# Six couples of embeddings transposed by VectorE and ScalarE instead of TensorE, in an eight-core recommender kernel

## The chip, the cores and the metric

The kernel runs on the 8 cores of one Trainium2 chip. Each core takes 256 of the 2048 samples and needs nothing from the others. The time of a run is that of its slowest core, in microseconds (us); several runs are given by their median.

## The reference

Forty fields are looked up in forty tables of 64-wide rows, every pair of fields is joined by a matrix of its own (64x64) into one number, and a small tower follows:

```python
e = jnp.stack([tbl_f[ids[:, f]] for f in range(40)], axis=1)     # [2048, 40, 64]
p, q = e[:, rowidx], e[:, colidx]                                # the 780 pairs of fields
z = jnp.einsum('bie,fie,bif->bi', p, param, q)                   # written out in short
h = jnp.concatenate([z, dense_ctx], axis=1)                      # 780 + 16 columns
h = jnp.maximum(h @ W_top1 + b_top1, 0.0)                        # 512
h = jnp.maximum(h @ W_top2 + b_top2, 0.0)                        # 256
y = h @ W_top3                                                   # 1
```

All of it is float32.

## The kernel before

Two fields make a couple; there are 20 couples, F = 0 to 19. The bilinear matmuls want a couple with its 2 x 64 embedding components on the 128 partitions and the 256 samples along the row. That is `pT[:, F, :]`. The first four couples come out in this shape from one-hot matmuls. The other sixteen are gathered by GpSimd's queue (line 278), one indirect DMA for each field and block of 128 samples. A gather leaves the samples on the partitions, in `stage`, two blocks of 128x128 for each couple. So each of these couples is **turned**: TensorE transposes its two blocks into a PSUM bank (`turn_couple`, line 455), and ScalarE copies the bank into `pT` (`take_couple`, line 326).

The pairs are done in 100 **halves**, h = 0 to 99. A half goes through three engines:

- `bilinear(h)` (line 479): TensorE multiplies pair matrices with couples into a slot of PSUM called `T`. There are three slots. A half needs the couples up to `NEEDS[h]`, and waits for them on `p_ready`. It also waits until VectorE has read the half three before it.
- The product (line 421): VectorE multiplies the slot with the other field of each pair, out of `pT`, into `prod`.
- `reduce(b)` (line 493): TensorE sums the products of a batch b (two halves) over the partitions into the bank `z`. Two batches are reduced together, after every fourth half: after half 4k+5 come batches 2k and 2k+1, whose products are those of halves 4k to 4k+3.

So TensorE's program has a fixed period of four halves and two reductions. Where the turn of a couple stands in it is set by a table. `FIRST_HALF[F]` is the first half that needs couple F, and the turn follows a few halves ahead of it:

```python
for F in range(COUPLES):
    TURN_AFTER.setdefault(max(-1, FIRST_HALF[F] - 1 - (EARLY_LEAD if F < LATE_FROM else LEAD)), []).append(F)
```

With `LEAD` = 2, couples 14 to 19, which are first needed by halves 45, 52, 60, 68, 76 and 85, are turned after halves 42, 49, 57, 65, 73 and 82. Counted in periods, halves 42 and 82 are the first of the four (4k+2), and halves 49, 57, 65 and 73 are the last (4k+5), behind the reductions. The last couple's second field is copied once more, to the place `OVER` in `pT` (line 328), which half 95 is the first to need.

Each engine runs its program in the order in which it is written, and waits at semaphores. GpSimd spaces its gathers with small additions (line 287). After the halves come the tower's matmuls (lines 518, 558 and 564) with ScalarE's ReLUs.

Of the kernel before, what the change touches and what calls it, by code (L numbers as in the profile page):

```python
# [12 lines left out]
P = 128  # L13
FIELDS, E = 40, 64
COUPLES = FIELDS // 2
# [9 lines left out]
LOOKED_COUPLES = [0, 1, 2, 3]  # L25
# [13 lines left out]
AHEAD = 5  # L39
# [47 lines left out]
NEEDS = [max(max(m, j // 2) for tiles in units_of(h) for m, j in tiles) for h in range(HALVES)]  # L87
FIRST_HALF = [min(h for h in range(HALVES) if NEEDS[h] >= F) for F in range(COUPLES)]
OVER = COUPLES
TURN_AFTER = {}  # L90
for F in range(COUPLES):
    TURN_AFTER.setdefault(max(-1, FIRST_HALF[F] - 1 - (EARLY_LEAD if F < LATE_FROM else LEAD)), []).append(F)


def build(B, CTX, table_rows, H1, H2):
# [5 lines left out]
    BLOCKS = B // P  # L101
# [6 lines left out]
    GATHERED_COUPLES = [F for F in range(COUPLES) if F not in LOOKED_COUPLES]  # L108
# [14 lines left out]
    with ctx:  # L123
        def sb(name, shape, dt=F32):
            return ctx.enter_context(nc.sbuf_tensor(name, shape, dt))
# [4 lines left out]
        def sem(name):  # L130
            return ctx.enter_context(nc.semaphore(name))
# [15 lines left out]
        onehot = sb("onehot", [P, ONEHOTS, 2 * B])  # L147
        stage = sb("stage", [P, len(GATHERED_COUPLES), BLOCKS, 2, E])
        pT = sb("pT", [P, COUPLES + 1, B])
        w = sb("w", [P, W_RING, WCOLS])  # L150
        prod = sb("prod", [P, PROD_RING, 2, 2, UNITS_PER_HALF, B])
        zs = sb("zs", [P, GROUPS, UNIT])
# [31 lines left out]
        def turned_values(F):  # L184

            if F not in LOOKED_COUPLES:
                return turn[:, :]
            bank, slot = divmod(LOOKED_COUPLES.index(F), 2)
            return T_slot(1 + slot)[:, UNIT * bank:UNIT * bank + B]
# [24 lines left out]
        gathered = [sem(f"gathered{i}") for i in range(len(GATHERED_COUPLES))]  # L214
        turned = sem("turned")
        p_ready = sem("p_ready")
        w_loaded = [sem(f"w_loaded{i}") for i in range(W_RING // BATCHES_PER_LOAD)]
        T_ready = sem("T_ready")
        prod_ready = sem("prod_ready")
# [47 lines left out]
        @block.gpsimd  # L267
        def _(pool):
            pool.memset(space[:, 0, :], 0.0).then_inc(space_cleared, 1)
            pool.wait_ge(space_cleared, 1)  # L270
            pool.wait_ge(ids_loaded, 16)
            for n, F in enumerate(GATHERED_COUPLES):
                if n >= AHEAD:
                    pool.wait_ge(turned, n - AHEAD + 1)
                for c in range(BLOCKS):
                    for x in range(2):
                        f = 2 * F + x
                        pool.indirect_dma_start(  # L278
                            out=stage[:, n, c, x, :], out_offset=None, in_=tables[f][:, :],
                            in_offset=bass.IndirectOffsetOnAxis(ap=idx[:, c, ORDER[f]:ORDER[f] + 1], axis=0),  # L280
                        ).then_inc(gathered[n], 16)
                        k = 2 * BLOCKS * n + 2 * c + x
                        if k < UNSPACED:
                            continue
                        if k > UNSPACED:
                            pool.wait_ge(spaced, k - UNSPACED)  # L286
                        pool.tensor_tensor(space[:, 1, :], space[:, 0, :], space[:, 0, :], ALU.add  # L287
                                           ).then_inc(spaced, 1)

        @block.scalar  # L290
        def _(act):
            act.dma_start(looked_ids[0:P:32, :], looked_ids_in).then_inc(looked_ids_loaded, 16)
            act.dma_start(row_of[:, :], row_of_in).then_inc(row_of_loaded, 16)

            def take_spread(n):

                act.wait_ge(ids_spread, n + 1)
                act.copy(ids_everywhere[0:SLICE_ROWS, n, :], spread[n][0:SLICE_ROWS, :]).then_inc(spread_taken, 1)

            def make_onehots(n):  # L300


                act.wait_ge(spread_taken, n + 1)
                shared = range(SHARED - 1, SLICES, SHARED)
                for k, t in enumerate(shared):
                    i = SLICES * n + t
                    if n:
                        act.wait_ge(act_onehot_made, i // SHARED - len(shared) + 1)
                    act.activation(distance[0:SLICE_ROWS, k, :],  # L309
                                   ids_everywhere[0:SLICE_ROWS, n, :],  # L310
                                   ACT.Abs, bias=row_of[:, t:t + 1], scale=-1.0).then_inc(distance_made, 1)
                for k, t in enumerate(shared):
                    i = SLICES * n + t
                    act.wait_ge(distance_made, i // SHARED + 1)
                    if i >= ONEHOTS:
                        act.wait_ge(onehot_used, (i - ONEHOTS) // SHARED + 1)
                    act.activation(onehot[0:SLICE_ROWS, i % ONEHOTS, :], distance[0:SLICE_ROWS, k, :],  # L317
                                   ACT.Relu, bias=ones[0:SLICE_ROWS, 0:1], scale=-1.0).then_inc(act_onehot_made, 1)

            def take_couple(F):  # L320

                if F in LOOKED_COUPLES:
                    act.wait_ge(onehot_used, SLICES // SHARED * (LOOKED_COUPLES.index(F) + 1))
                else:
                    act.wait_ge(turned, GATHERED_COUPLES.index(F) + 1)
                act.copy(pT[:, F, :], turned_values(F)).then_inc(p_ready, 1)  # L326
                if F == COUPLES - 1:
                    act.copy(pT[0:E, OVER, :], turned_values(F)[E:P, :]).then_inc(p_ready, 1)

            def take_z(g):  # L330

                act.wait_ge(reduced, min(SLOTS * (g + 1), BATCHES))
                cols = UNIT if g < FULL_GROUPS else B
                act.copy(zs[:, g, 0:cols], z[:, 0:cols]).then_inc(z_taken, 1)  # L334

            act.wait_ge(ones_ready, 1)
            act.activation(started[:, :], ones[:, 0:1], ACT.Relu)
            act.wait_ge(looked_ids_loaded, 16)
            for n in (1, 3):
                act.copy(ids_as_floats[32 * n:32 * n + 1, :], looked_ids[32 * n:32 * n + 1, :]  # L340
                         ).then_inc(act_floats_made, 1)
            take_spread(0)
            act.wait_ge(row_of_loaded, 16)
            make_onehots(0)
            take_spread(1)

            act.wait_ge(tables_loaded[0], 64)
            act.dma_start(consts[:, :], consts_in).then_inc(consts_loaded, 16)
            act.dma_start(ctx_t[:, :], ctx_in).then_inc(ctx_loaded, 16)
            for n, F in enumerate(LOOKED_COUPLES):  # L350
                if n + 2 < len(LOOKED_COUPLES):
                    take_spread(n + 2)
                if n + 1 < len(LOOKED_COUPLES):
                    make_onehots(n + 1)
                take_couple(F)
            for h in range(-1, HALVES):
                for b in reduced_after(h):
                    if (b + 1) % SLOTS == 0:
                        take_z(b // SLOTS)
                for F in TURN_AFTER.get(h, ()):  # L360
                    if F not in LOOKED_COUPLES:
                        take_couple(F)
            take_z(GROUPS - 1)
            act.wait_ge(tower_loaded, 32)
            for m in range(M1):

                act.wait_ge(h1_summed, m + 1 + (m + 1) % 2)
                act.activation(h1[:, m, :], h1_sums[:, B * m:B * (m + 1)], ACT.Relu,
                               bias=b1[:, m:m + 1]).then_inc(h1_ready, 1)
            for m in range(M2):  # L370
                act.wait_ge(h2_summed, m + 1)
                act.activation(h2[:, m, :], h2_sums[m], ACT.Relu,  # L372
                               bias=b2[:, m:m + 1]).then_inc(h2_ready, 1)
            act.wait_ge(y_summed, 1)
            act.copy(y_sb[:, :], y_sums).then_inc(y_ready, 1)  # L375

        @block.vector
        def _(dve):
# [37 lines left out]
            for h in range(HALVES):  # L416
                b, half = divmod(h, 2)
                dve.wait_ge(T_ready, h + 1)
                if half == 0 and b >= PROD_RING:
                    dve.wait_ge(reduced, b - PROD_RING + 1)  # L420
                dve.tensor_tensor(prod[:, b % PROD_RING, half, :, :, :],  # L421
                                  T_slot(h).rearrange("p (t v n) -> p t v n", t=2, v=UNITS_PER_HALF),
                                  couples_of(h), ALU.mult).then_inc(prod_ready, 1)

        @block.tensor
        def _(pe):
# [212 lines left out]
```

## Time and profile before

| | |
|---|---|
| median of 3 runs | 193.48 us (193.34 to 194.34) |
| the profiled run | 193.47 us, of which the slowest core's span is 191.9 us |
| spans of the 8 cores | 190.7 to 191.9 us |
| granted clock of TensorE | 1.0 of full speed (2.4 GHz) in all slices |
| busy share of the span | TensorE 97%, VectorE 68%, GpSimd 49%, ScalarE 14% |

The profile is that of one execution on its slowest core, here core 3. What lies between the span and the run's time, 1.6 us, is start and end outside the program's instructions. A busy share says how long an engine had work, not whether the end of the kernel hung on it; for that one reads the chain of work that ended last, and the waits. In the rows PE is TensorE's matmuls, PEld its loading of weights, DVE is VectorE, ACT is ScalarE and POOL is GpSimd; L421 is line 421 of the kernel before.

### The profile page before, as it was taken

How to read it: one execution, taken by the hardware profiler on the slowest of the kernel's cores; microseconds unless marked ns; L12 is line 12 of the kernel's file. 1: busy time of each engine (PE TensorE's matmuls, PEld its weight loads, DVE VectorE, ACT ScalarE, POOL GpSimd, SP SyncE). 2: the span in 40 equal slices, each digit the busy share in tenths (PEclk: the TensorE clock that was granted, in tenths of full speed). 3: DMA queues.
4: the chain of work that ended last, by engine and by line, in shares of the span. 5: the costliest groups of instructions: out<-in, count | busy, mean ns of one | idle time of the engine just before them, and what ended most of it. 6: DMA issues, size and time to landing. Idle time of an engine off the chain costs nothing.

```text
span 191.9 us, 3962 instructions; the slowest of 8 cores (190.7 to 191.9 us)
## 1 busy us (share of the span) xinstructions
PE 185.3 (97%) x1470; PEld 115.9 (60%) x1470; DVE 130.8 (68%) x129; ACT 27.2 (14%) x56; POOL 94.9 (49%) x130
## 2 busy tenths in 40 slices
PE   6998999999997999999999999999999999999995
PEld 5466775566544655466555576555666555587682
DVE  2599286976677677977779877779877779850000
ACT  4869410000000001000000000100001000010032
POOL 2888888998888888988888800000000000000000
PEclk9999999999999999999999999999999999999999
DMA  5894156224441454668543223332033300000000
GB/s 79 234 285 153 21 162 204 66 87 133 130 119 35 130 180 138 187 230 268 160 132 86 75 103 113 109 108 77 37 111 113 109 0 3 0 0 3 0 0 0
DMA packets 8654, 20.05 MB, mean 105 GB/s; under 512 B 2239, under 2 KB 2384, under 8 KB 8636
## 3 DMA queue, kind: packets, MB, share of 16 engines
q1 hardware_dynamic: 6274, 17.56, 28.4%
q0 software_dynamic: 2048, 2.10, 6.0%
q8 instruction: 12, 0.20, 0.5%
q10 hardware_dynamic: 314, 0.14, 0.3%
q14 instruction: 6, 0.05, 0.1%
HBM read 19.80 MB, written 0.00 MB: 103 GB/s over the span
## 4 chain that ended last, share of the span: by engine, by line
PE 67%; POOL 24%; DMA 4%; issue 3%; ACT 0%; POOLq 0%; ACTq 0%
PE T L479 37%; PE z L493 18%; POOL stage L278 16%; POOL space L287 8%; PE T L518 7%; DMA stage<-tbl,idx 3%; PE turn L455 2%; PE T L558 2%; PE z L500 1%; DMA idx<-ids 1%; PE T L564 1%; PE z L505 0%; ACT h L372 0%; POOLq L286 0%; ACT y_sb L375 0%
## 5 line engine op out<-in xcount | busy, mean ns | idle before, releaser
L421 DVE TENSOR_TENSOR prod<-T,pT 128x1024 f32<-128x1024 f32 x100 | 115.9, 1218 | 35.5 <-PE T L479 29.7
L479 PE MATMUL T<-pT,w 64*128 64x256 f32 x800 | 97.5, 388 | 0.0
L479 PEld LDWEIGHTS T<-pT,w 64*128 64x128 f32 x800 | 74.2, 186 | 27.9 <-issue 21.8
L278 POOL DMA_INDIRECT stage<-tbl,idx x64 | 61.8, 965 | 12.9 <-POOL space L287 9.2
L493 PE MATMUL z<-prod,consts_sb 128*32 128x512 f32 x384 | 46.2, 598 | 0.0
L287 POOL TENSOR_TENSOR space<-space 128x200 f32<-128x200 f32 x61 | 32.7, 536 | 1.1
L493 PEld LDWEIGHTS z<-prod,consts_sb 128*32 128x32 f32 x384 | 10.0, 109 | 22.3 <-issue 22.3
L326 ACT COPY pT<-turn 128x256 f32<-128x256 f32 x16 | 6.0, 372 | 101.0 <-PE turn L455 83.1
L441 PE MATMUL T<-onehot,looked_tables 125*64 125x256 f32 x128 | 15.0, 382 | 1.4 <-ACT onehot L317 0.7
L389 DVE TENSOR_SCALAR onehot<-ids_everywhere,row_of_sb 125x512 f32<-125x512 f32 x24 | 13.5, 637 | 2.2 <-issue 2.2
L441 PEld LDWEIGHTS T<-onehot,looked_tables 125*64 125x64 f32 x128 | 10.4, 136 | 5.9 <-issue 3.6
L518 PE MATMUL T<-zs,w_sb 128*128 128x256 f32 x56 | 12.6, 383 | 0.0
L518 PEld LDWEIGHTS T<-zs,w_sb 128*128 128x128 f32 x56 | 10.5, 190 | 2.1 <-issue 0.7
L334 ACT COPY zs<-z 128x512 f32<-128x512 f32 (+1 forms) x4 | 2.1, 532 | 46.9 <-PE z L493 35.9
L455 PEld LDWEIGHTS turn<-consts_sb,stage 128*128 128x128 f32 x32 | 3.2, 140 | 9.0 <-issue 9.0
L455 PE MATMUL turn<-consts_sb,stage 128*128 128x128 f32 x32 | 7.0, 300 | 1.1 <-DMA stage<-tbl,idx 1.1
L528 PE MATMUL T<-zeros 128*128 128x256 f32 x12 | 4.9, 569 | 1.7 <-DVE zeros L406 1.7
L309 ACT ACTIVATE distance<-ids_everywhere,row_of_sb 125x512 f32<-125x512 f32 x8 | 5.4, 722 | 0.1
L317 ACT ACTIVATE onehot<-distance,ones 125x512 f32<-125x512 f32 x8 | 5.3, 712 | 0.0
L528 PEld LDWEIGHTS T<-zeros 128*128 128x128 f32 x12 | 3.2, 283 | 2.5 <-issue 1.9
L558 PE MATMUL T<-h,w_sb 128*128 128x256 f32 x16 | 3.7, 384 | 0.0
L558 PEld LDWEIGHTS T<-h,w_sb 128*128 128x128 f32 x16 | 3.0, 190 | 0.6 <-issue 0.2
(32 smaller groups left out, 19.0 us busy)
## 6 DMA issues: line engine op xcount, KB each, us to landing
w<-param SPq DMA_DIRECT2D x25, 512.0 KB
looked_tables<-tbl SPq DMA_DIRECT2D x8, 224.0 KB
w_sb<-w SPq DMA_DIRECT2D x7, 256.0 KB
stage<-tbl,idx POOLq DMA_INDIRECT x64
w_sb<-w SPq DMA_DIRECT2D x1, 512.0 KB
looked_tables<-tbl SPq DMA_DIRECT2D x8, 26.0 KB
consts_sb<-consts ACTq DMA_DIRECT2D x1, 111.0 KB
idx<-ids SPq DMA_DIRECT2D x1, 40.0 KB, 2.0
```

The source lines that it names most:

```text
L278: pool.indirect_dma_start(out=stage[:, n, c, x, :], out_offset=None, in_=tables[f][:, :], in_offset=bass.IndirectOffsetOnAxis(ap=idx[:, c, ...
L287: pool.tensor_tensor(space[:, 1, :], space[:, 0, :], space[:, 0, :], ALU.add).then_inc(spaced, 1)
L326: act.copy(pT[:, F, :], turned_values(F)).then_inc(p_ready, 1)
L389: dve.tensor_scalar(onehot[0:SLICE_ROWS, i % ONEHOTS, :], ids_everywhere[0:SLICE_ROWS, n, :], row_of[:, t:t + 1], None, ALU.is_equal).then ...
L421: dve.tensor_tensor(prod[:, b % PROD_RING, half, :, :, :], T_slot(h).rearrange("p (t v n) -> p t v n", t=2, v=UNITS_PER_HALF), couples_of( ...
L441: mm = pe.matmul(turned_values(F)[E * x:E * (x + 1), :], looked_tables[0:SLICE_ROWS, 2 * n + x, t, :], onehot[0:SLICE_ROWS, i % ONEHOTS, B ...
L455: mm = pe.transpose(turn[:, P * c:P * (c + 1)], stage[:, n, c, :, :].rearrange("p x e -> p (x e)"), ident)
L479: mm = pe.matmul(T_slot(h)[:, UNIT * t + B * v:UNIT * t + B * (v + 1)], w[rows, b % W_RING, cols], pT[rows, couple, :], start=True, stop=True)
L493: mm = pe.matmul(z[32 * v:32 * v + 32, :].rearrange("p (t n) -> p t n", t=2), sel(s), prod[:, b % PROD_RING, half, :, u, :], start=(s == 0 ...
L518: mm = pe.matmul(h1_sums[:, B * m:B * (m + 1)], w1[:, k, P * m:P * (m + 1)], zs[:, g, B * t:B * (t + 1)], start=(k == 0 and B * m % UNIT = ...
L528: pe.matmul(T_slot(1)[:, 0:B], zeros[:, 0:P], zeros[:, :], start=True, stop=True)
L558: mm = pe.matmul(h2_sums[m], w2[:, k, P * m:P * (m + 1)], h1[:, k, :], start=(k == 0), stop=(k == M1 - 1))
```

## The change

Couples 14 to 19 are no longer turned by TensorE. VectorE transposes a couple's whole 128x256 piece of `stage` in one instruction that turns each square of 32x32 within itself, into a new tile `squares` with room for two couples. The squares then still stand in the wrong places: a square of row block r and column block a belongs in row block a and column block r. ScalarE moves them, with 16 copies per couple. Each copy takes 32 partitions and the two sample blocks at once (32 x 2 x 32 elements). The sixteenth copy raises `p_ready`. Both steps stand after half `FIRST_HALF[F] - 6`, that is after halves 39, 46, 54, 62, 70 and 79.

```diff
+BLOCKS_FROM, BLOCKS_LEAD, SQUARE = 14, 5, 32
+BLOCKS_AFTER = {FIRST_HALF[F] - 1 - BLOCKS_LEAD: F for F in range(BLOCKS_FROM, COUPLES)}
 TURN_AFTER = {}
-for F in range(COUPLES):
+for F in range(BLOCKS_FROM):
     TURN_AFTER.setdefault(max(-1, FIRST_HALF[F] - 1 - (EARLY_LEAD if F < LATE_FROM else LEAD)), []).append(F)
...
         pT = sb("pT", [P, COUPLES + 1, B])
+        squares = sb("squares", [P, 2, BLOCKS, P])
...
             for n, F in enumerate(GATHERED_COUPLES):
                 if n >= AHEAD:
-                    pool.wait_ge(turned, n - AHEAD + 1)
+                    pool.wait_ge(turned, min(n - AHEAD + 1, BLOCKS_FROM - len(LOOKED_COUPLES)))
...
+            def place_squares(F):
+
+                act.wait_ge(squares_turned, F - BLOCKS_FROM + 1)
+                places = pT[:, F, :].rearrange("p (c r n) -> p c r n", c=BLOCKS, n=SQUARE)
+                for a in range(P // SQUARE):
+                    for r in range(P // SQUARE):
+                        placed = act.copy(places[SQUARE * a:SQUARE * (a + 1), :, r, :],
+                                          squares[SQUARE * r:SQUARE * (r + 1), F % 2, :,
+                                                  SQUARE * a:SQUARE * (a + 1)])
+                placed.then_inc(p_ready, 1)
                 if F == COUPLES - 1:
-                    act.copy(pT[0:E, OVER, :], turned_values(F)[E:P, :]).then_inc(p_ready, 1)
+                    act.wait_ge(p_ready, COUPLES)
+                    act.copy(pT[0:E, OVER, :], pT[E:P, F, :]).then_inc(p_ready, 1)
...
                 for F in TURN_AFTER.get(h, ()):
                     if F not in LOOKED_COUPLES:
                         take_couple(F)
+                if h in BLOCKS_AFTER:
+                    place_squares(BLOCKS_AFTER[h])
...
                                   couples_of(h), ALU.mult).then_inc(prod_ready, 1)
+                if h in BLOCKS_AFTER:
+                    F = BLOCKS_AFTER[h]
+                    dve.wait_ge(gathered[GATHERED_COUPLES.index(F)], 16 * 2 * BLOCKS)
+                    if F - BLOCKS_FROM >= 2:
+
+                        dve.wait_ge(p_ready, F - 1)
+                    dve.transpose(squares[:, F % 2, :, :].rearrange("p c f -> p (c f)"),
+                                  stage[:, GATHERED_COUPLES.index(F), :, :, :].rearrange("p c x e -> p (c x e)")
+                                  ).then_inc(squares_turned, 1)
```

On TensorE, around couple 15, which half 52 needs first. Before, the turn stands behind the reductions that follow half 49; the rows are the second reduction, the turn, and halves 50, 51 and 52 (four matmuls each):

```order
L493 MATMUL z<-prod,consts_sb 32x512 [waits prod_ready]
L493 MATMUL z<-prod,consts_sb 32x512 x3
L455 MATMUL turn<-consts_sb,stage 128x128 [waits p_ready,gathered11]
L455 MATMUL turn<-consts_sb,stage 128x128
L479 MATMUL T<-pT,w 128x256 [waits prod_ready]
L479 MATMUL T<-pT,w 128x256 x3
L479 MATMUL T<-pT,w 128x256 [waits prod_ready]
L479 MATMUL T<-pT,w 128x256 x3
L479 MATMUL T<-pT,w 128x256 [waits w_loaded3,prod_ready,p_ready]
```

The same place of the change:

```order
L522 MATMUL z<-prod,consts_sb 32x512 [waits prod_ready]
L522 MATMUL z<-prod,consts_sb 32x512 x3
L508 MATMUL T<-pT,w 128x256 [waits prod_ready]
L508 MATMUL T<-pT,w 128x256 x3
L508 MATMUL T<-pT,w 128x256 [waits prod_ready]
L508 MATMUL T<-pT,w 128x256 x3
L508 MATMUL T<-pT,w 128x256 [waits w_loaded3,prod_ready,p_ready]
```

The two transposes are gone; half 52 still waits for the couple on `p_ready`. On ScalarE, from the last couples that it takes from the bank `turn` to the end of the couples, before:

```order
L326 COPY pT<-turn 128x256 [waits turned] x9
L334 COPY zs<-z 128x512 [waits reduced]
L326 COPY pT<-turn 128x256 [waits turned] x4
L334 COPY zs<-z 128x512 [waits reduced]
L326 COPY pT<-turn 128x256 [waits turned] x3
L328 COPY pT<-turn 64x256
L334 COPY zs<-z 128x512 [waits reduced]
```

And in the change, through couples 16 to 19:

```order
L340 COPY pT<-squares 32x2x32 [waits squares_turned]
L340 COPY pT<-squares 32x2x32 x15
L340 COPY pT<-squares 32x2x32 [waits squares_turned]
L340 COPY pT<-squares 32x2x32 x15
L352 COPY zs<-z 128x512 [waits reduced]
L340 COPY pT<-squares 32x2x32 [waits squares_turned]
L340 COPY pT<-squares 32x2x32 x15
L340 COPY pT<-squares 32x2x32 [waits squares_turned]
L340 COPY pT<-squares 32x2x32 x15
L346 COPY pT<-pT 64x256 [waits p_ready]
L352 COPY zs<-z 128x512 [waits reduced]
```

One copy of 128x256 for each couple has become sixteen of 32x2x32. On VectorE the products of all halves stood in one row (100 in a run); in the change they are parted by the transposes, here from the one-hots to the third of the six:

```order
L409 TENSOR_SCALAR onehot<-ids_everywhere,row_of_sb 125x512 x24
L441 TENSOR_TENSOR prod<-T,pT 128x1024 x40
L450 STREAM_TRANSPOSE squares<-stage 128x256
L441 TENSOR_TENSOR prod<-T,pT 128x1024 x7
L450 STREAM_TRANSPOSE squares<-stage 128x256
L441 TENSOR_TENSOR prod<-T,pT 128x1024 x8
L450 STREAM_TRANSPOSE squares<-stage 128x256
```

The first transpose stands behind the product of half 39, the next behind that of half 46.

## Rows read from the trace of the kernel before

**Rows 1.** The page: busy time of each engine, share of the span, instructions.

```profile
PE 185.3 (97%) x1470; PEld 115.9 (60%) x1470; DVE 130.8 (68%) x129; ACT 27.2 (14%) x56; POOL 94.9 (49%) x130
```

**Rows 2.** The chain that ended last, in order: start us, us, what.

```profile
55.07 5.25 DMA stage<-tbl,idx
...
60.45 0.41 PE turn L455 x2
...
87.15 1.06 PE T L479 x8
88.22 0.37 PE turn L455 x2
88.59 2.79 PE T L479 x24
91.38 1.85 PE z L493 x16
93.23 3.75 PE T L479 x32
96.99 1.85 PE z L493 x16
98.84 0.37 PE turn L455 x2
...
188.26 0.48 ACT h L372
188.74 0.14 issue
188.88 1.04 PE T L564 x4
```

**Rows 3.** Timeline of VectorE: start us, us, what, idle time ahead and its releaser.

```profile
82.79 4.62 DVE L421 TENSOR_TENSOR prod<-T,pT 128x1024 f32<-128x1024 f32 x4 [1.46 <-PE T L479]
88.41 3.72 DVE L421 TENSOR_TENSOR prod<-T,pT 128x1024 f32<-128x1024 f32 x3 [0.99 <-PE T L479]
...
94.48 2.36 DVE L421 TENSOR_TENSOR prod<-T,pT 128x1024 f32<-128x1024 f32 x2 [1.23 <-PE T L479]
```

**Rows 4.** Timeline of GpSimd: the last gather of couple 14.

```profile
75.04 0.95 POOL L278 DMA_INDIRECT stage<-tbl,idx  x1 [0.16 <-POOL space L287]
```

**Rows 5.** Groups of VectorE by shape: busy us, mean ns of one.

```profile
L389 DVE TENSOR_SCALAR onehot<-ids_everywhere,row_of_sb 125x512 f32<-125x512 f32 x24 | 13.5, 637 | 2.2 <-issue 2.2
L406 DVE MEMSET zeros<- 128x256 f32 x1 | 0.3, 272 | 0.0
L408 DVE CAST spreader<-ones 128x128 fp32r<-128x128 f32 x1 | 0.2, 164 | 0.0
```

**Rows 6.** Groups of ScalarE by shape: busy us, mean ns of one.

```profile
L326 ACT COPY pT<-turn 128x256 f32<-128x256 f32 x16 | 6.0, 372 | 101.0 <-PE turn L455 83.1 <-issue 17.8
L340 ACT CAST ids_as_floats<-looked_ids_sb 1x512 fp32r<-1x512 int32 x2 | 1.2, 615 | 0.0
L298 ACT COPY ids_everywhere<-z 125x512 f32<-125x512 f32 x1 | 0.6, 577 | 0.0
L375 ACT COPY y_sb<-T 1x256 f32<-1x256 f32 x1 | 0.4, 361 | 0.8 <-PE T L564 0.8
L337 ACT ACTIVATE started<-ones 128x1 f32<-128x1 f32 x1 | 0.2, 203 | 0.0
```

**Rows 7.** Timeline of ScalarE: instructions that follow each other directly.

```profile
3.99 1.25 ACT L340 CAST ids_as_floats<-looked_ids_sb 1x512 fp32r<-1x512 int32 x2
...
9.20 0.56 ACT L298 COPY ids_everywhere<-T 125x512 f32<-125x512 f32 x1
9.66 0.58 ACT L298 COPY ids_everywhere<-z 125x512 f32<-125x512 f32 x1
```

**Rows 8.** Timeline: a turn on TensorE and the copy that it releases.

```profile
98.77 0.44 PE L455 MATMUL turn<-consts_sb,stage 128*128 128x128 f32 x2
...
99.30 0.37 ACT L326 COPY pT<-turn 128x256 f32<-128x256 f32 x1 [10.25 <-PE turn L455]
```

More of the change, by code:

```diff
@@ L216, in build @@
         p_ready = sem("p_ready")
+        squares_turned = sem("squares_turned")
         w_loaded = [sem(f"w_loaded{i}") for i in range(W_RING // BATCHES_PER_LOAD)]
```

## The prediction, made before the change was run

> **What bounds the kernel now.** I read the page's busy shares first, then the chain that ended last, then the timelines of the engines that the change loads. By the shares TensorE is the engine to look at and ScalarE is nearly free: 97% against 14% [rows 1]. A share alone proves nothing, so the chain comes next. Up to 60 us it runs through GpSimd's gathers: the gather issued at 55.07 lands 5.25 us later, and the turn of couple 11 begins at 60.45 [rows 2]. From there to the tower's last few matmuls every piece is TensorE, one behind the other with no gap: four halves (3.75 us), two reductions (1.85 us), and now and then a turn of 0.37 us. A period without a turn takes 96.99 - 91.38 = 5.61 us [rows 2]. So after 60 us a microsecond taken off TensorE is a microsecond off the kernel, as long as no other engine becomes late. All six turns that go lie in that stretch.
>
> VectorE shows how much room there is beside it. It starts its first product of a period at 94.48, 1.25 us after the period's first half began on TensorE (93.23); two products take 2.36 us and four take 4.62 [rows 2, 3], so one follows the other every 1.14 us. At the period without a turn ahead of it, it was idle for 0.99 us before it could start [rows 3].
>
> **What goes: the turns.** A turn that stands behind the reductions costs its piece, 0.37 us (98.84 to 99.21). One that stands inside the four halves costs more: from 87.15 to 91.38 the halves with their turn take 4.23 us, against 3.76 (93.23 to 96.99) without [rows 2], so 0.47. Couples 15 to 18 are of the first kind, 14 and 19 of the second: 4 x 0.37 + 2 x 0.47 = 2.42 us. The six ScalarE copies from the bank, 0.372 us each [rows 6], go too, but nothing waited for them on the chain.
>
> **What comes on VectorE: six transposes.** The trace has none. It reads and writes 256 elements per partition. Below stands a memset of the same shape, 0.272 us; above, an operation on twice the elements, 0.637 us; a copy of 128 takes 0.164 [rows 5]. On the line between the last two, 256 elements take 0.32 us, which I take. The products behind the transpose are late by that. Cover: the reduction of half 4k+2 and 4k+3 is the second of its pair, so it starts 3.75 + 0.93 us into the period, and the second product ends at 1.25 + 2.36 = 3.61: 1.07 us of room. The last product ends at 5.87, and the next period's first could start at 6.86: 0.99 us of room. Even a transpose at the upper end is covered by both. If it took more than 0.99 us, the excess would next meet the third half of the following period, which needs its slot read.
>
> VectorE also waits for the gather, three halves or more earlier than TensorE did, and products queue behind that wait. The tightest is couple 14: its last gather is issued at 75.04 [rows 4] and lands, at 5.25 us [rows 2], at about 80.3. The product of half 39 is the second from 82.79 [rows 3], so it ends near 85.1. That is 4.8 us of room, and later couples have more. GpSimd's own wait on `turned` is met earlier than before, since ten turns are done by couple 13. No DMA is moved.
>
> **What comes on ScalarE: the chain of sixteen copies.** This is the disputed term. TensorE now waits for a couple on this chain: transpose, release of ScalarE, sixteen copies, release of TensorE. The deadline, counted from the start S of the period's first half on TensorE: couples 15 to 18 are transposed behind the first product, from S + 1.25 + 1.14 = S + 2.39, and needed by the third half of the next period, at S + 5.61 + 2 x 0.94 = S + 7.49. That leaves 5.10 us. Couples 14 and 19 are transposed behind the second product, from S + 3.53, and needed by the fourth half, at S + 8.43: 4.90 us. The releases: 98.77 + 0.44 = 99.21 to 99.30, 0.09 us, into ScalarE [rows 8], and 0.14 us from ScalarE to TensorE [rows 2]. With the transpose the chain is 0.32 + 0.09 + 0.14 + 16c = 0.55 + 16c, and it is in time if c, the step from one copy to the next, is at most 0.284 us (four couples) and 0.272 us (two).
>
> What is c? From 256 to 512 elements a copy goes from 0.372 to 0.577 us, 0.80 ns an element [rows 6]. A conversion of 512 elements from SBUF to SBUF takes 0.615, so one of 64 takes 0.615 - 448 x 0.0008 = 0.26; the one with a single element takes 0.203, which gives 0.25 [rows 6]. The step can be shorter than the duration: two copies of 0.56 us start 0.46 apart, an overlap of 0.10, whereas two conversions at different start partitions take 1.25 together and don't overlap at all [rows 7]. So c lies between 0.15 and 0.28 us. The new copies change their start partition every time, like the two conversions, so I take 0.27. Then 16c = 4.3 and the chain is 4.87 us: within 5.10, and just within 4.90. At 0.28 the two tight couples would be late by 0.13 us each. At 0.15 the chain is 2.95 us and there are two microseconds to spare. The Trainium skill, in "ScalarE: Activation LUTs", section "What ACT_TABLE_LOAD costs", gives 186 ns + 0.833 ns an element and an overlap of about 93 ns for instructions back to back. By an estimate from that page, c would be 0.15 and no couple late; rows 7 show that overlap for one pair and not for the other.
>
> The copy to `OVER` comes behind couple 19's, over ten halves ahead of half 95, and costs nothing. ScalarE's copy of `z` after half 65 may stand behind couple 17's copies for up to 1.5 us; TensorE needs the bank back only four halves (3.75 us) later.
>
> **The sum.** 193.47 (the profiled run: span 191.9 and 1.6 around it; the median is 193.48) - 2.42 + 0 = 191.05 us, 1.3% less; with the tight couples late at c = 0.28, 191.3.
>
> **Rivals.**
>
> *Part of it is given back.* The chain is late by some tenths: a transpose at its upper end (0.637) with c = 0.27 makes 5.19, late by 0.09 at four couples and 0.29 at two, 0.94 in all: 192.0. For it speaks that the margin is small at the upper c; against it, that the overlap seen once would leave two microseconds. Range 191.6 to 192.9. Chance 0.12.
>
> *Slower: ScalarE's copies set the pace.* If a copy of 32 x 2 x 32 costs what a row of 256 does whatever its length, 0.361 us [rows 6], the chain is 6.33 us. TensorE then waits 1.23 us at four couples and 1.43 at two, 7.8 us together: 193.47 - 2.42 + 7.8 = 198.9. It decides from c = 0.305: there 4 x 0.33 + 2 x 0.53 = 2.4 us of waiting eat the whole gain. For it: sixteen pieces of a broken-up shape, which no row shows. Against it: 0.203 us for a single element, and a slope through 256 and 512. Chance 0.08. The Trainium skill speaks for this side: "VectorE: DVE Perf Modes", section "Rules for kernel authors", gives a whole 128x128 transpose to TensorE if it may end in PSUM, since VectorE's turns only squares. By that rule the change loses; no row here shows TensorE with time to spare, and ScalarE is where the rest of the transpose is paid.
>
> *No gain.* The turns go, and TensorE waits for something else that was hidden just behind it: products that arrive late, or weights. The transposes take 0.32 of 0.99 us, and no wait of TensorE's after 60.45 is for a load, so little speaks for it. About 193.4. Chance 0.05.
>
> **How the numbers follow.** The forecast, 190.8 to 191.6, has 0.75; then 0.12, 0.08 and 0.05. I predict 191.1 us. A measurement of this kernel can tell about 0.5% from no change, that is 192.5 to 194.4. Faster: the forecast and half of the first rival with a little more, 0.81. Same: the rest of that rival and the third, 0.10. Slower: the second and a remainder, 0.09. For eight in ten the range must hold the forecast and most of the first rival: 190.7 to 192.5.
>
> **What would show it.** Right, if in the new profile TensorE's periods from 80 us on all take 5.61 us, with no wait for ScalarE at halves 45, 52, 60, 68, 76 and 85; the transposes take 0.27 to 0.4 us; and ScalarE steps from copy to copy in 0.15 to 0.28 us. Wrong, if a wait of TensorE for `pT` stands ahead of those halves: then c or the transpose is longer than taken. A wait of TensorE for `prod` would mean that VectorE's room was misread, and an idle VectorE ahead of its first transpose that the gather comes late.

## The result, and the profile after

The change runs in 191.83 us (median of four), the kernel before in 193.68 us beside it: a ratio of 0.9897, 95% interval 0.9862 to 0.9933. One of the four runs was disturbed (224.53 us, at a lower granted clock on some cores; the others took 191.67 to 191.92), and the ratios here and below go by undisturbed runs alone. Forecast were 191.1 us and a ratio of 0.988. The profiled run took 191.67 us, its slowest core's span 189.8.

The run's time also holds how soon a core's gathers come, which differs from core to core and run to run. So the rest of this document measures one stretch as well: from the first matmul of couple 12's turn, which the change leaves alone, to the tower's first matmul. In the chain of the kernel before that is 170.02 - 70.45 = 99.57 us:

```profile
70.45 0.37 PE turn L455 x2
...
170.02 7.10 PE T L518 x32
```

And in the chain of the change 167.95 - 70.59 = 97.36 us (line 484 is the turn, 508 the halves, 522 the reductions, 547 the tower):

```profile
70.59 0.37 PE turn L484 x2
...
85.44 1.85 PE z L522 x16
87.29 3.86 PE T L508 x32
91.15 1.85 PE z L522 x16
93.00 3.76 PE T L508 x32
96.76 1.85 PE z L522 x16
98.62 3.75 PE T L508 x32
...
141.63 1.85 PE z L522 x16
143.48 3.86 PE T L508 x32
...
167.95 7.10 PE T L547 x32
```

On all eight cores the stretch is 99.55 to 99.59 us before and 97.36 to 97.39 after: 2.21 us less, against 2.42 forecast. What is missing stands in the chain: the periods of halves 42 to 45 (at 87.29) and 82 to 85 (at 143.48) take 3.86 us for their halves, all others 3.75 or 3.76 as before [rows 2]. These two hold the first need of couples 14 and 19.

The page shows which engine now has the work of the turns: TensorE is at 97% as it was [rows 1], ScalarE has gone from 14% to 26%.

```profile
PE 184.4 (97%) x1458; PEld 114.4 (60%) x1458; DVE 132.6 (70%) x135; ACT 48.7 (26%) x146; POOL 95.2 (50%) x130
```

The two new kinds of instruction, with their shortest, median and longest time in ns:

```profile
L450 DVE STREAM_TRANSPOSE squares<-stage x6: 433/434/436, 85.2 to 141.4; 128x256 f32<-128x256 f32 x6
L340 ACT COPY pT<-squares x96: 240/242/246, 85.7 to 145.7; 32x64 f32<-32x64 f32 x96
```

The timeline of core 0 around couple 14, with half 45's loading of weights at 89.99:

```profile
82.93 2.36 DVE L441 TENSOR_TENSOR prod<-T,pT 128x1024 f32<-128x1024 f32 x2 [1.46 <-PE T L508]
84.27 0.76 PEld L508 LDWEIGHTS T<-pT,w 64*128 64x128 f32 x8 [0.20 <-issue]
85.20 0.43 DVE L450 STREAM_TRANSPOSE squares<-stage 128x256 f32<-128x256 f32 x1
85.73 4.05 ACT L340 COPY pT<-squares 32x64 f32<-32x64 f32 x16 [6.50 <-issue]
88.54 4.62 DVE L441 TENSOR_TENSOR prod<-T,pT 128x1024 f32<-128x1024 f32 x4 [0.66 <-PE T L508]
89.99 0.76 PEld L508 LDWEIGHTS T<-pT,w 64*128 64x128 f32 x8 [0.31 <-issue]
```

The sixteen copies end at 85.73 + 4.05 = 89.78. One follows the other every (4.05 - 0.242) / 15 = 0.254 us. TensorE loads half 45's weights 0.21 us after that, with 0.31 us of idle time ahead instead of the 0.20 of other periods (84.27). The release of TensorE takes 0.14 us [rows 2], so the couple is ready for the matmul at 89.92, within a tenth of when half 45 starts. It looks as if the copies came a tenth too late. The experiments ask whether they did.

### The profile page after: what moved, and what is told of

Same layout as the page of the kernel before. It is cut to its first block, busy times and chain, and to the rows that moved or that the text cites. A ratio compares the mean times of both kernels' runs of the same rounds, so it can differ in the third digit from the quotient of the medians.

```text
span 189.8 us, 4033 instructions; the slowest of 8 cores (188.1 to 189.8 us)
## 1 busy us (share of the span) xinstructions
PE 184.4 (97%) x1458; PEld 114.4 (60%) x1458; DVE 132.6 (70%) x135; ACT 48.7 (26%) x146; POOL 95.2 (50%) x130
## 4 chain that ended last, share of the span: by engine, by line
PE 84%; POOL 10%; DMA 3%; issue 1%; ACT 0%; DVE 0%; POOLq 0%; ACTq 0%
PE T L508 42%; PE z L522 20%; PE T L470 8%; PE T L547 7%; POOL stage L284 6%; POOL space L293 3%; PE T L557 3%; DMA stage<-tbl,idx 3%; PE T L587 2%; PE turn L484 1%; PE z L529 1%; PE T L593 1%; PE T L564 0%; PE z L534 0%; ACT h L392 0%
## 5 line engine op out<-in xcount | busy, mean ns | idle before, releaser
L340 ACT COPY pT<-squares 32x64 f32<-32x64 f32 x96 | 23.2, 242 | 42.9 <-DVE squares L450 29.2
L332 ACT COPY pT<-turn 128x256 f32<-128x256 f32 x10 | 3.7, 372 | 46.7 <-PE turn L484 33.4
L470 PEld LDWEIGHTS T<-onehot,looked_tables 125*64 125x64 f32 x128 | 9.4, 145 | 5.9 <-issue 1.6
L557 PE MATMUL T<-zeros 128*128 128x256 f32 x12 | 5.8, 658 | 1.7 <-DVE zeros L426 1.7
L484 PE MATMUL turn<-consts_sb,stage 128*128 128x128 f32 x20 | 4.4, 299 | 1.3 <-DMA stage<-tbl,idx 1.3
L557 PEld LDWEIGHTS T<-zeros 128*128 128x128 f32 x12 | 3.7, 328 | 2.9 <-issue 2.1
L484 PEld LDWEIGHTS turn<-consts_sb,stage 128*128 128x128 f32 x20 | 2.0, 140 | 5.2 <-issue 5.2
```

Source lines behind the costliest of these rows:

```text
L340: placed = act.copy(places[SQUARE * a:SQUARE * (a + 1), :, r, :], squares[SQUARE * r:SQUARE * (r + 1), F % 2, :, SQUARE * a:SQUARE * (a + 1)])
L470: mm = pe.matmul(turned_values(F)[E * x:E * (x + 1), :], looked_tables[0:SLICE_ROWS, 2 * n + x, t, :], onehot[0:SLICE_ROWS, i % ONEHOTS, B ...
L484: mm = pe.transpose(turn[:, P * c:P * (c + 1)], stage[:, n, c, :, :].rearrange("p x e -> p (x e)"), ident)
L557: pe.matmul(T_slot(1)[:, 0:B], zeros[:, 0:P], zeros[:, :], start=True, stop=True)
```

## The experiments

All figures for "the stretch" are those defined above. Three questions were open: whether the change gains only by the turns, what c (the prediction's step from one copy to the next) hangs on, and where the 0.11 us at halves 45 and 85 comes from.

**The change again**, beside other kernels.

> The change itself, run beside the next two. Ratio to before 0.988 to 0.990; the stretch from the turn of couple 12 to the tower 97.36 us (before 99.57).

Ratio 0.9903 (0.9878 to 0.9928), stretch 97.36 to 97.39 us. The gain holds in a second set of runs.

**The new work left out.**

```diff
-                    dve.transpose(squares[:, F % 2, :, :]..., stage[:, ...]).then_inc(squares_turned, 1)
+                    dve.tensor_copy(squares[:, F % 2, 0, 0:1], ones[:, 0:1]).then_inc(squares_turned, 1)
...
-                        placed = act.copy(places[...], squares[...])
+                act.copy(pT[:, F, :], pT[:, F - BLOCKS_FROM, :]).then_inc(p_ready, 1)
```

> Leaves out the transposes and the placing of couples 14 to 19: VectorE writes one element in the place of each transpose, and ScalarE makes one 128x256 copy of another couple in the place of the sixteen, so these couples hold wrong values. Theory (the gain is the six turns, and what the change pays is only the wait of 0.1 us at halves 45 and 85): from the first matmul of half 38 to the tower's first matmul 86.06 us (before 88.48, the change 86.27), every period 5.61 us. Rival (the added work costs more than those two waits, by slowing its neighbours): clearly below 86.0 us.

Ratio 0.9895 (0.9863 to 0.9926). The stretch is 97.36 to 97.38 us, the same as with the work in. So the transposes and copies cost the end nothing. But the theory's second half fell: the two waits are still there, although couple 14's one copy ended at 84.22, four microseconds ahead. Half 45's weights are loaded after the same 0.31 us of idle time as in the change:

```profile
85.59 2.46 PEld L501 LDWEIGHTS T<-pT,w 64*128 64x128 f32 x24 [0.84 <-issue]
88.36 0.76 PEld L501 LDWEIGHTS T<-pT,w 64*128 64x128 f32 x8 [0.31 <-issue]
```

**The new work added to the kernel before.**

```diff
+        spare = sb("spare", [P, COUPLES - BLOCKS_FROM, B])
...
                         take_couple(F)
+                        if F >= BLOCKS_FROM:
+                            place_squares(F)        # as in the change, but into spare
```

> The kernel before with the added work on top: TensorE still turns all couples, and VectorE's six transposes and ScalarE's 96 copies are made as well, into a spare tile that nothing reads, each couple's copies behind its own copy from PSUM. Theory (both fit into idle time): the stretch from couple 12's turn to the tower stays at 99.57 us within 0.1, the run within 0.5% of before. Rival (the products or the turns' copies are slowed or delayed by it): some tenths to a microsecond longer.

Ratio 1.0 (0.9965 to 1.0036), stretch 99.56 to 99.57 us. Six transposes and 96 copies beside the products and turns slow neither. Both halves of the forecast's account are thus shown apart: the turns are the gain, and the new work delays nothing where it has the time.

**The new work one half later.**

```diff
-BLOCKS_FROM, BLOCKS_LEAD, SQUARE = 14, 5, 32
+BLOCKS_FROM, BLOCKS_LEAD, SQUARE = 14, 4, 32
```

> Both steps one half later (after FIRST_HALF - 5): halves 40 and 80 are the third of their period, 47, 55, 63 and 71 the second. Room until the couple is needed: 8.43 - 4.67 = 3.76 us at two couples, 7.49 - 3.53 = 3.96 at four. Theory A (the chain is transpose 0.43, release 0.09, copies 4.05, and 0.44 from the last copy to the matmul, since the wait stands ahead of the loading of weights: 5.01 us): late by 1.25 twice and 1.05 four times, 6.7 us in all, the stretch 92.8 us, the run near 198. Theory B (release into TensorE 0.14 us as in the prediction, 4.71): 4.9 us late, the stretch 91.0. Rival C (the deadline does not matter, the 0.1 us at halves 45 and 85 come from something else): 86.3.

197.24 us in one run, slower than before. The stretch is 102.91 to 102.97 us, 5.57 more than the change (by the expectation's count 91.84, between A and B, and C is out). The timeline of its slowest core shows couple 14:

```profile
86.52 0.43 DVE L450 STREAM_TRANSPOSE squares<-stage 128x256 f32<-128x256 f32 x1
87.05 4.05 ACT L340 COPY pT<-squares 32x64 f32<-32x64 f32 x16 [7.63 <-DVE squares L450]
91.21 0.76 PEld L508 LDWEIGHTS T<-pT,w 64*128 64x128 f32 x8 [1.34 <-issue]
91.24 1.13 PE L508 MATMUL T<-pT,w 64*128 64x256 f32 x8 [0.97 <-ACT pT L340]
...
102.43 1.62 PEld L508 LDWEIGHTS T<-pT,w 64*128 64x128 f32 x16 [1.07 <-issue]
102.46 1.78 PE L508 MATMUL T<-pT,w 64*128 64x256 f32 x14 [0.70 <-ACT pT L340]
```

From the transpose's start to the matmul it is 91.24 - 86.52 = 4.72 us, and the release of TensorE takes 91.24 - 91.10 = 0.14, as in [rows 2]. So B's chain is the right one, and theory A's 0.44 us is out. TensorE idles 0.97 us at two couples and 0.70 at four (B: 0.95 and 0.75), 4.74 together. That leaves out a part of each stop: without a stop, the next half's first matmul starts 0.21 us after the matmul ahead, while that one's record lasts 0.38 us, and the idle time counts only from its end. The loading of weights shows the whole stop: 1.34 us of idle time instead of 0.20 at two couples, 1.07 at four, which is 2 x 1.14 + 4 x 0.87 = 5.76 us. Within 0.03 that is the 5.57 and the two 0.11 us that the change itself loses at halves 45 and 85. So the couples come 0.19 and 0.12 us later than B had it. B's chain was right, and its room, counted like the prediction's, was too long by that.

**The copies kept on their own partitions.**

```diff
-                                          squares[SQUARE * r:SQUARE * (r + 1), F % 2, :,
+                                          squares[SQUARE * a:SQUARE * (a + 1), F % 2, :,
```

> Every copy reads the partitions that it writes (the squares are not moved between partitions, so couples 14 to 19 hold wrong values); count, shape and size of the copies are the same, and four in a row have the same start partition. Theory (a copy overlaps the one before it only where both use the same partitions): steps of 0.15 us within four, 16 copies in about 2.8 us (the change 4.05), halves 45 and 85 not late, the stretch 86.06 us. Rival (this shape, or SBUF to SBUF, never overlaps): 4.05 us as in the change, the stretch 86.27.

Sixteen copies now take 2.75 us instead of 4.05, each still about 0.24:

```profile
85.98 2.75 ACT L340 COPY pT<-squares 32x64 f32<-32x64 f32 x16 [6.50 <-DVE squares L450]
```

With three steps of 0.254 at the changes of partitions, twelve are left for (2.75 - 0.238 - 0.76) / 12 = 0.146 us; the single starts in the trace agree (0.144 to 0.152 within four copies, 0.247 to 0.251 between fours). So the overlap of 0.1 us between ScalarE instructions is there for this shape too, and goes when the next one starts at other partitions. A change of the source's partitions is enough: in the change the destination's stay for four copies too, and no step there is shorter than 0.25. That is what rows 7 had hinted at. The stretch is 97.36 to 97.39 us: with the copies done 1.3 us sooner, halves 45 and 85 are as late as ever.

**The new work one half earlier**, and the same with VectorE's program moved on by 16 instructions.

```diff
-BLOCKS_FROM, BLOCKS_LEAD, SQUARE = 14, 5, 32
+BLOCKS_FROM, BLOCKS_LEAD, SQUARE = 14, 6, 32
```
```diff
+            for i in range(16):
+                dve.memset(pad[:, i:i + 1], 0.0)
             for h in range(HALVES):
```

> Both steps one half earlier (after FIRST_HALF - 7: halves 38, 45, 53, 61, 69 and 78). Theory (the only thing the change pays is that the chain is 0.1 us late at halves 45 and 85): no wait left, 0.21 us less than the change, the stretch from couple 12's turn to the tower 97.15 us. Rival (the earlier place makes VectorE wait for the gather of couple 14, or delays its products): longer than the change's 97.36.

Ratio 0.9929 (0.9907 to 0.9952). On cores 0 to 5 the stretch is 97.72 to 97.73 us, 0.36 more than the change instead of the expected 0.21 less (cores 6 and 7 lost time to something else ahead of half 42). The timeline of core 0:

```profile
103.13 0.43 DVE L450 STREAM_TRANSPOSE squares<-stage 128x256 f32<-128x256 f32 x1
104.56 4.62 DVE L441 TENSOR_TENSOR prod<-T,pT 128x1024 f32<-128x1024 f32 x4 [1.00 <-PE T L508]
105.90 0.76 PEld L508 LDWEIGHTS T<-pT,w 64*128 64x128 f32 x8 [0.56 <-issue]
105.93 1.14 PE L508 MATMUL T<-pT,w 64*128 64x256 f32 x8 [0.19 <-DVE prod L441]
```

Behind couple 16's transpose the product starts 1.00 us after it ends; behind couples 17 and 18 it is 0.64. TensorE's fourth half is late by the same 0.36.

> The kernel with both steps one half earlier, and sixteen tiny memsets on VectorE ahead of the halves, which only move the place of the later instructions in its program. There VectorE's first product behind couple 16's transpose came 0.36 us late on all cores, and TensorE's fourth half with it. Theory (the delay belongs to a place in VectorE's instruction stream): it moves to another place or vanishes, the stretch from couple 12's turn to the tower changes from 97.73 us. Rival (it belongs to couple 16's transpose): again 0.36 us late there, 97.73.

The delay is gone (row of the same product, core 0), and the stretch is 97.36 to 97.37 us:

```profile
104.37 4.62 DVE L444 TENSOR_TENSOR prod<-T,pT 128x1024 f32<-128x1024 f32 x4 [0.64 <-PE T L511]
```

So the 0.36 us does not belong to the transpose. It went when the place in VectorE's program moved; why, these runs don't show. And with or without more lead, the stretch never falls below the change's: the 0.11 us is not a matter of being ready.

**Couple 13 as well.**

```diff
-BLOCKS_FROM, BLOCKS_LEAD, SQUARE = 14, 5, 32
+BLOCKS_FROM, BLOCKS_LEAD, SQUARE = 13, 6, 32        # couple 13 with a lead of 5
```

> As the kernel with both steps one half earlier, and couple 13 goes the same way, transposed after half 33; its last gather lands only some tenths of a microsecond to 1.4 us before that. Theory (each turn inside the four halves is worth 0.47 us): the stretch from couple 12's turn to the tower 96.68 us, the run 0.7 us below the change. Rival (VectorE waits for couple 13's gather, the products behind it are late, and TensorE waits): the gain is lost on some or all cores.

Ratio 0.9866 (0.9832 to 0.99). Stretch 96.89 to 96.91 us on seven cores, 97.14 on one: 0.46 below the change for one more turn. The expected 96.68 is missed by the two times 0.11 us, which remain.

**The order of two waits.** `bilinear(h)` waits for the product of the half three before and, where a couple is first needed, for the couple.

```diff
-                if h >= T_SLOTS:
-                    pe.wait_ge(prod_ready, h - T_SLOTS + 1)
...
                 if h == 0 or NEEDS[h] > NEEDS[h - 1]:
                     pe.wait_ge(p_ready, NEEDS[h] + 1)
+                if h >= T_SLOTS:
+                    pe.wait_ge(prod_ready, h - T_SLOTS + 1)
```

> The change, with a half's wait for its couple written ahead of its wait for the product three halves before, no other edit. Theory (at halves 45 and 85, the fourth of their period, TensorE is released by VectorE's first product with nothing to spare, and the couple's wait, though long fulfilled, comes behind it and takes 0.11 us): the loading of weights for half 45 begins 0.20 us after the one before it, as in other periods, not 0.31, and the stretch from couple 12's turn to the tower falls from 97.37 to 97.16 us on all cores. Rival (the 0.11 us is something else at these halves): 97.37.

A miss: stretch 97.37 to 97.41 us, ratio 0.9895 (0.9867 to 0.9923), half 45's weights again behind 0.31 us. The order in which the two are written doesn't matter.

> The same order of waits, and couple 13 goes the way of couples 14 to 19, all with the lead of the change. Theory (the two gains add up): 97.37 - 0.21 - 0.46 = 96.70 us on cores whose gather for couple 13 is in time; the run 0.7 us below the change, a ratio to before near 0.986. Rival (couple 13's gather comes late on the slowest core): stretch 96.9 and more there, and no gain in the run.

Stretch 97.27 to 97.32 us, ratio 0.989 (0.9852 to 0.9929). The expected 96.70 did not come: the order gives nothing, and the product of half 54 is late by 0.36 us again, which takes most of couple 13's 0.46. In this kernel no transpose stands directly ahead of it, but as many instructions as in the kernel with the steps one half earlier: 54 products and 3 transposes. The count alone does not decide either: in the change it falls on couple 16's transpose, which starts 1.14 us after the product ahead of it, like the other transposes.

**More such waits, and fewer.** First a second wait, always fulfilled, at eleven other fourth halves; then, on the kernel with couple 13, the waits of halves 45 and 85 moved one half ahead.

```diff
+                elif h > 45 and h % 4 == 1 and h < 95:
+                    pe.wait_ge(p_ready, NEEDS[h] + 1)
```
```diff
-                if h == 0 or NEEDS[h] > NEEDS[h - 1]:
-                    pe.wait_ge(p_ready, NEEDS[h] + 1)
+                due = h + 1 if h in (44, 84) else h
+                if h not in (45, 85) and (h == 0 or NEEDS[due] > NEEDS[h - 1]):
+                    pe.wait_ge(p_ready, NEEDS[due] + 1)
```

> The change, with a wait for couples that have long been placed added to eleven more fourth halves (49, 53, 57, 61, 65, 69, 73, 77, 81, 89 and 93). Theory (a second wait there costs 0.105 us each): the stretch from couple 12's turn to the tower grows by 11 x 0.105 = 1.16, from 97.37 to 98.5 us. Rival: it stays at 97.37, and the 0.11 us of halves 45 and 85 has another cause.

Stretch 98.68 to 98.70 us: 1.32 more than the change, 0.12 for each wait. Every fourth half now has the gap of half 45:

```profile
88.73 0.76 PEld L510 LDWEIGHTS T<-pT,w 64*128 64x128 f32 x8 [0.31 <-issue]
...
94.45 0.76 PEld L510 LDWEIGHTS T<-pT,w 64*128 64x128 f32 x8 [0.31 <-issue]
...
100.17 0.76 PEld L510 LDWEIGHTS T<-pT,w 64*128 64x128 f32 x8 [0.31 <-issue]
```

> Both steps one half earlier and couple 13 too, as before, and TensorE waits for couples 14 and 19 one half sooner, at halves 44 and 84, the third of their period, instead of 45 and 85; VectorE's program is the same as in the kernel that began with couple 13. Theory (a second wait on the fourth half of a period costs TensorE 0.11 us, whatever it waits for): stretch from couple 12's turn to the tower 96.91 - 0.21 = 96.70 us, the run near 0.985 of before. Rival (the 0.11 us belongs to these halves for another reason, or the couples are late at the earlier wait): 96.9 or more.

The gap ahead of half 45 is back to 0.20:

```profile
87.43 0.76 PEld L509 LDWEIGHTS T<-pT,w 64*128 64x128 f32 x8 [0.20 <-issue]
```

The stretch is 96.67 to 96.70 us on all cores, as expected, and the run 190.27 us, a ratio of 0.9839 (0.9811 to 0.9868): the lowest of all, though only the stretch sets it clearly apart from the kernel with couple 13 alone. So the 0.11 us is the price of a second wait on an instruction that TensorE is released to at the last moment. The third halves that wait for a couple as well (52, 60, 68 and 76, and here 44 and 84) don't pay it. How a second wait takes that time, the runs don't show.

## Why the prediction was right, and where it was not

The time came out inside the range of 190.7 to 192.5, and the main mechanism is the one forecast: TensorE's turns were on the chain, and the work that replaces them lies beside it. A stall of 0.21 us was not in the sum, and the room at two couples was misread. By its steps:

- **The turns.** 2.42 us were forecast, 2.21 came. Those behind the reductions gave 0.37 each. For couples 14 and 19, inside the halves, 0.47 each was mis-sized: 4.23 us before [rows 2] became 3.86, a gain of 0.37. The missing 0.10 is a stall that the turn itself had hidden. A period's fourth half waits for the period's first product. In the change's timeline its weights are loaded at 84.27, about 0.12 us after that product's end, so TensorE has no time to spare there. Before, the turn gave VectorE 0.37 us to get ahead: half 45's weights were loaded 0.51 us after that product's end. In the change it is 0.22, and the second wait at this half shows. The more-and-fewer pair of runs shows its price. The prediction named a wait hidden just behind the turn only as its third rival, and gave it no term in the sum.
- **The transposes.** Taken at 0.32 us, measured 0.434: inside the bounds of the sum, beyond the 0.4 named as a sign. The next product starts 0.36 us after the transpose does (85.20 to 85.56), so the products behind it are late by a third of a microsecond, near what was taken. VectorE had the room: it still waits 0.66 us for TensorE afterwards, where it was 0.99 [rows 3]. One sentence was wrong: an excess over the room would meet the fourth half of the next period, not the third. The 0.36 us runs show that it then passes to TensorE in full.
- **The gather.** Nothing waited for it: on all cores the six transposes follow their products without a gap.
- **The copies.** c was taken as 0.27, measured 0.254, without overlap, for the reason given (other start partitions). The chain is 4.72 us against 4.87 forecast: the transpose was 0.11 longer than taken, the sixteen copies 0.27 shorter. "ScalarE: Activation LUTs" of the Trainium skill, in "What ACT_TABLE_LOAD costs", gives an overlap of about 93 ns back to back. The trace agrees where four copies share their partitions (a step of 0.146 by the count above) and not where they change them.
- **The room.** It was mis-sized: 4.90 us at the two tight couples and 5.10 at the four. In the change half 45's first matmul starts at 90.02, 4.82 us after the transpose's start at 85.20. Without the second wait's 0.11 that is 4.71, and at the four couples it is 4.98 by the same trace. So the chain of 4.72 took the whole room at the tight couples. That nothing was late there is in part luck: with the transpose as measured and c as taken, the chain would have been 4.98 us, 0.27 over the room.
- **The sign.** The text said that a wait of TensorE ahead of these halves would mean that c or the transpose is longer than taken. The gap was there, and it meant neither. Leaving out all the copies did not remove it.
- **The rivals.** By its time the run lies just above the forecast's 190.8 to 191.6, in the band of the first rival, whose mechanism did not come true: no time hung on the chain, as the runs without the copies and with shorter ones show. What was given back, 0.21 us, is in kind the third rival's, a wait hidden just behind the turns, at a small part of its size. What lateness costs shows in the run with one half less: TensorE then waits at all six couples and the kernel is slower than before. The Trainium skill, in "VectorE: DVE Perf Modes", section "Rules for kernel authors", gives a 128x128 transpose to TensorE if it may end in PSUM. Here that was the slower way: 0.37 us of TensorE were bought for 0.43 of VectorE and 4.05 of ScalarE, and only TensorE's counted.
- **The run.** The profiled run fell by 1.80 us and its slowest core's span by 2.1. With the stretch at 2.21, the rest is 0.14 us of a later start (70.59 against 70.45) and 0.3 outside the span (1.87 against 1.57), within what runs of one kernel differ by. With the 0.21 us of the two stalls that closes the sum: 191.05 + 0.21 + 0.14 + 0.30 = 191.70.

## What to carry to other kernels

When one engine is the whole chain, work is worth moving off it even at ten times its engine time, as long as every hand-over fits its window; work out that window from the period, half by half, and move the step one place to test it. When a step is removed, ask also which tight wait it had been hiding on the same engine. A small stall that appears at a new hand-over need not come from it: take the new work away and see whether the stall goes.

## What the runs showed of the hardware that was not expected

- A second semaphore wait on a TensorE instruction that is released with nothing to spare cost 0.11 to 0.12 us, though long fulfilled, and whichever was written first (eleven more: 1.32 us; two fewer: 0.21 us less).
- ScalarE copies of 0.24 us followed each other every 0.146 us on the same partitions and every 0.254 us when the source's start partition changed.
- VectorE started one product 0.36 us late on every core in two kernels with the same count of instructions ahead of it, whatever stood directly ahead; the cause stays open.
- A stop of TensorE cost 0.17 us more than the idle time between its matmuls' records (1.14 against 0.97, 0.87 against 0.70); the idle time of its weight loading showed the whole.
